# TensorE's second-layer batches: 30 written-out copies or one hardware loop (graph layers on one core)

## The chip, the cores and the metric

The kernel runs on one core of one Trainium2 chip. The metric is the device time of one execution in microseconds (us), from the first to the last instruction with the small parts around them. An execution of the kernel before takes 3408.55 us in the median of three.

## The reference, cut to what matters

Two graph layers over x (32 batches, 512 nodes, 512 features) with one 512 x 512 adjacency matrix:

```python
# layer 0
y = einsum('nm,bmd->bnd', adj, x) @ weight + bias
x = layernorm(x + y)
# layer 1: attention with 8 heads of 64, masked where adj == 0
q, k, v = split(x @ w_qkv)
attn = softmax(where(adj == 0, -inf, q @ k.T * 64 ** -0.5))
o = (attn @ v) @ w_proj + b_proj
x = layernorm(x + o + layernorm(o) * ln_gamma + ln_beta)
```

Everything is float32. Each product is split in a high and a low part (`x_hi`, `x_lo` and so on), and three matmuls make one product: hi x hi, hi x lo, lo x hi.

## The kernel before, in words

The first layer runs from 11 to about 765 us. TensorE's program there has batches 0 and 1 written out and batches 2 to 31 in a hardware loop (`pe.Fori(2, B, 1)`, L370), with 128 matmuls in an iteration: 48 in `y` (L339), 32 transposes in `turn_two` (L231) and 48 in `z` (L352).

The second layer follows. A batch has 16 steps, four for each of four pairs of heads. Step k turns the probabilities of both heads (`turn`, 16 transposes at L816), makes the scores of step k + 3 (`scores`, L800), and fills the time in between with projection matmuls: V of this batch in group 0, the output projection of the batch before in group 1, Q and K of the next batch in groups 2 and 3 (`half_pair`, L849 and L851, always two matmuls of 64 rows that run side by side). The last step of each group has probabilities times V (`attend_v`, L840). A batch has 256 transposes and 608 other matmuls, 864 in all, each with a weight load (PEld) of its own. The waits that matter below are in `ready_to_turn` (L808), one EVENT_SEMAPHORE and one wait at the last fill matmuls ahead of every `turn`, and in `attend_v` (L825). The last thing in a batch is `ready_to_turn` for the next batch with two more matmuls of `attend_v` behind it; the next batch begins with `turn`.

TensorE's program of the second layer is written out: batch 0, then batches 1 to 30 from a Python `for`, then batch 31. On ScalarE, VectorE, GpSimd and SyncE the middle batches of both layers are hardware loops already. ScalarE's batch begins with `pt_hi` of the probabilities just turned (L1020), then come `pt_lo` on VectorE (L1131) and the others.

Of the kernel before, what the change touches and what calls it, by code (L numbers as in the profile page):

```python
# [31 lines left out]
def graph_layers(nc, x, adj, w0, b0, wqkv, wproj, bproj, gamma, beta, out):  # L32
    B, N, D = x.shape
# [18 lines left out]
    with ExitStack() as whole:  # L52
# [483 lines left out]
        with ExitStack() as second:  # L536
# [250 lines left out]
            def _(pe):  # L787
# [100 lines left out]
                def v_matmuls(b, first, count):  # L888
                    for g in range(first, first + count):
                        n, run, (m, s) = g // 24 * 2, g // 12 % 2, divmod(g % 12, 3)  # L890
                        if g % 24 == 0:
                            if isinstance(b, int) and b == 0:
                                pe.wait_ge(qklo_made, 6 + n)
                            elif n == 0:
                                pe.wait_ge(qklo_made, b * 8 + 6)
                            else:
                                pe.wait_ge(ot_summed, b * 8)
                        elif g % 12 == 0:
                            pe.wait_ge(v_half, b * 4 + (n + 2))
                        a, c = ((xt_hi, w_hi), (xt_hi, w_lo), (xt_lo, w_hi))[s]  # L900
                        pieces = half_pair([g_bank[n], g_bank[n + 1]],
                                           [a[:, m, (n + w) * P:(n + w + 1) * P] for w in range(2)],
                                           [c[:, 2, m, :]] * 2, run, g % 12 == 0, g % 12 == 11)
                        if g % 12 == 11:
                            for piece in pieces:
                                piece.then_inc(v_done if run else v_half, 1)
# [91 lines left out]
                v_matmuls(0, 0, sum(EARLY) - 1)  # L998
                ready_to_turn(0, 0)
                v_matmuls(0, sum(EARLY) - 1, 1)  # L1000

                batch(0, last_part=False)
                for b in range(1, B - 1):
                    batch(b)
                batch(B - 1, more=False)
                project(B, 0, 48)
# [276 lines left out]
```

## Time and profile before

| what | value |
|---|---|
| median of 3 executions | 3408.55 us (3407.43 to 3411.8) |
| the profiled execution | 3408.55 us, span 3406.7 us |
| mean granted TensorE clock | 0.989 |
| TensorE busy | 3326.9 us, 98% |
| VectorE busy | 2683.6 us, 79% |
| ScalarE busy | 2211.3 us, 65% |
| GpSimd busy | 1831.5 us, 54% |
| HBM traffic | 81 GB/s over the span |

The span is what lies between the first and the last instruction of the profiled execution; 1.85 us lie around it. Stretches are given in us from the span's start.
### The profile page before, as it was taken

The numbers are of one execution on the slowest core, as the hardware profiler recorded it, in microseconds if no ns is written. First come the engines' busy times: TensorE is split into PE (matmuls) and PEld (weight loads), VectorE is DVE, ScalarE is ACT, GpSimd is POOL, SyncE is SP. The second block draws the span as 40 slices with busy tenths as digits, with TensorE's granted clock in tenths as the row PEclk, the third lists the DMA queues.
The fourth block names the chain that finished last, engine by engine and source line by source line (L and its number), as shares of the span: only waits on it lengthen the run. The fifth ranks groups of instructions, "written<-read, shape, count | busy, mean of one in ns | idle before, by whom it ended". The sixth has DMA issues, their size and how long they took to land.

```text
span 3406.7 us, 87775 instructions
## 1 busy us (share of the span) xinstructions
PE 3326.9 (98%) x31760; PEld 2761.2 (81%) x31760; DVE 2683.6 (79%) x6557; ACT 2211.3 (65%) x4629; POOL 1831.5 (54%) x2559
## 2 busy tenths in 40 slices
PE   7999999998999999999999999999999999999995
PEld 6888888886888888888888888888888888888884
DVE  7666666665788888888888888888888888888886
ACT  4444444434677777777777777777777777777774
POOL 4555555542355555555555555555555555555555
PEclk9999999998999999999999999999999999999997
DMA  5565565562111111111221111111111111122110
GB/s 188 170 197 176 172 194 179 172 189 80 29 54 51 54 51 51 51 51 56 68 67 52 51 51 51 54 51 53 51 51 53 51 51 51 51 67 67 57 38 35
DMA packets 345168, 279.61 MB, mean 82 GB/s; under 512 B 13664, under 2 KB 275808, under 8 KB 344928
## 3 DMA queue, kind: packets, MB, share of 16 engines
q1 hardware_dynamic: 344928, 275.83, 26.6%
q8 instruction: 222, 3.64, 0.5%
q14 instruction: 18, 0.15, 0.0%
HBM read 141.56 MB, written 134.22 MB: 81 GB/s over the span
## 4 chain that ended last, share of the span: by engine, by line
PE 65%; issue 15%; DVE 10%; POOL 9%; ACT 0%; SPq 0%; POOLq 0%; DMA 0%; DVEq 0%
PE bank L849 34%; PE bank L840 14%; PE bank L800 8%; PE bank L816 6%; POOL xb L302 5%; DVE ot L1149 4%; POOL ub L296 4%; DVE pt_lo L1131 3%; DVE probs L1114 2%; PE bank L851 1%; DVE inv_sums L1123 1%; DVE bias_row L1114 0%; PE bank L339 0%; POOL rstd L307 0%; DMA x_lo<-ut_lo 0%
## 5 line engine op out<-in xcount | busy, mean ns | idle before, releaser
L1020 ACT ACTIVATE pt_hi<-bank 128x512 fp32r<-128x512 f32 x1024 | 556.9, 596 | 663.8 <-PE bank L816 648.8
L1013 ACT ACTIVATE probs<-probs,bias_row 128x512 f32<-128x512 f32 x1024 | 733.9, 725 | 16.9 <-DVE bias_row L1114 8.3
L731 POOL TENSOR_SCALAR probs<-probs,inv_sums 128x480 f32<-128x480 f32 (+1 forms) x1024 | 688.9, 686 | 0.0
L1114 DVE CUSTOM_DVE_ANT_0 probs<-bank,mask_bias 128x512 f32<-128x512 f32 x1024 | 661.5, 684 | 8.3 <-PE bank L800 4.1
L1131 DVE TENSOR_TENSOR pt_lo<-bank,pt_hi 128x512 fp32r<-128x512 f32 x1024 | 657.4, 684 | 2.0 <-ACT pt_hi L1020 2.0
L728 POOL TENSOR_TENSOR probs<-probs,inv_sums 128x32 f32<-128x32 f32 x512 | 123.7, 242 | 832.5 <-DVE inv_sums L1123 832.5
L849 PE MATMUL bank<-x_hi,w_hi 64*128 64x512 f32 x1024 | 413.0, 403 | 13.4 <-DMA x_lo<-ut_lo 5.7
L851 PE MATMUL bank<-x_hi,w_hi 64*128 64x512 f32 x1024 | 413.2, 403 | 0.0
L849 PE MATMUL bank<-x_lo,w_hi 64*128 64x512 f32 x1024 | 409.9, 400 | 0.0
L851 PE MATMUL bank<-x_lo,w_hi 64*128 64x512 f32 x1024 | 409.7, 400 | 0.0
L816 PEld LDWEIGHTS bank<-ident,probs 64*128 64x128 f32 x8192 | 338.8, 139 | 74.1 <-POOL probs L731 6.7
L849 PE MATMUL bank<-x_hi,w_lo 64*128 64x512 f32 x1024 | 397.9, 389 | 0.0
L851 PE MATMUL bank<-x_hi,w_lo 64*128 64x512 f32 x1024 | 397.7, 388 | 0.0
L1123 DVE RECIPROCAL inv_sums<-sums 128x2 f32<-128x2 f32 x512 | 83.6, 163 | 350.6 <-PE bank L816 337.7
L816 PE MATMUL bank<-ident,probs 64*128 64x64 f32 x8192 | 339.6, 223 | 7.7 <-DVE pt_lo L1131 5.0
L391 ACT ACTIVATE u<-res,shift,rstd 128x512 f32<-128x512 f32 x128 | 104.5, 817 | 308.4 <-DVE shift L474 308.4
L840 PE MATMUL bank<-pt_hi,v 64*128 64x512 f32 x2048 | 296.4, 404 | 5.2 <-ACT pt_hi L1020 5.1
L749 POOL TENSOR_TENSOR t<-t,gamma_row 128x512 f32<-128x512 f32 x124 | 160.6, 1295 | 233.8 <-ACT t L1049 233.8
L840 PE MATMUL bank<-pt_lo,v 64*128 64x512 f32 x2048 | 280.5, 389 | 0.3
L307 POOL TENSOR_TENSOR rstd<-var_eps,half_neg 128x1 f32<-128x1 f32 x128 | 95.9, 750 | 338.2 <-DVE var_eps L469 338.2
L840 PEld LDWEIGHTS bank<-pt_hi,v 64*128 64x128 f32 x2048 | 208.2, 186 | 49.5 <-issue 34.3
L849 PEld LDWEIGHTS bank<-x_hi,w_hi 64*128 64x128 f32 x1024 | 189.5, 185 | 56.4 <-DVE ot L1149 14.1
(108 smaller groups left out, 10763.6 us busy)
## 6 DMA issues: line engine op xcount, KB each, us to landing
x_in<-in_x_dram SPq DMA_DIRECT2D x32, 1024.0 KB, 5.2
u_beta_rows<-ub SPq DMA_DIRECT2D x32, 1024.0 KB, 4.4
ut_hi<-ut_hi_sb SPq DMA_DIRECT2D x128, 256.0 KB, 4.1
ut_lo<-ut_lo_sb SPq DMA_DIRECT2D x128, 256.0 KB, 3.8
x_hi<-ut_hi SPq DMA_DIRECT2D x128, 256.0 KB, 4.4
x_lo<-ut_lo SPq DMA_DIRECT2D x128, 256.0 KB, 4.7
out_dram<-o SPq DMA_DIRECT2D x128, 256.0 KB, 3.2
ub_row<-u_beta_rows SPq DMA_DIRECT2D x124, 256.0 KB, 2.7
```

What stands on the lines that cost most here:

```text
L302: pool.tensor_tensor(xb[:, j, :], x_in[:, j, :], b0_row[:], ALU.add).then_inc(xb_made, 1)
L731: pool.tensor_scalar(probs[:, k % 2, a, cols], probs[:, k % 2, a, cols], inv_sums[:, k % 4, a:a + 1], 0.0, ALU.mult, ALU.add)\
L749: pool.tensor_tensor(t[:], t[:], gamma_row[:], ALU.mult).then_inc(gamma_done, 1)
L800: last = pe.matmul(s_bank[a][:], l[h, pair, n * P:(n + 1) * P], r[h, pair, :], start=i == 0, stop=i == 2)
L816: last = pe.transpose(t_bank[i][:, cols], probs[h, k % 2, a, m * P:(m + 1) * P], ident[h, h])
L840: last = pe.matmul(o_bank[a][:], w, part[h, a, m, :], start=first and m == 0, stop=end and m == T - 1)
L849: top = pe.matmul(banks[run][:], left[run][TOP], right[run][TOP], start=run == 0 and first, stop=run == 1 and end)
L851: bottom = pe.matmul(banks[1 - run][:], left[1 - run][BOTTOM], right[1 - run][BOTTOM], start=run == 0 and first, stop=run == 1 and end)
L1013: act.activation(probs[:, k % 2, a, :], probs[:, k % 2, a, :], ACT.Exp, bias=bias_row[:, k % 4, a:a + 1], scale=-1.0, accum_out=sums[:, k ...
L1020: act.activation(turned_into(pt_hi, k, i), turned(i), ACT.Copy).then_inc(pthi_made, 1)
L1114: dve.tensor_tensor_reduce(probs[:, k % 2, a, :], s_bank[a][:], mask_bias[:, k % T, :], -SCALE, 3.0e38, ALU.add, ALU.min, bias_row[:, k % ...
L1131: dve.tensor_tensor(turned_into(pt_lo, k, i), turned(i), f32(turned_into(pt_hi, k, i)), ALU.subtract).then_inc(ptlo_made, 1)
```

## The change

TensorE's middle batches of the second layer go from the Python loop into a hardware loop. The loop's body is the same function `batch` with b as a register, so all its waits take their values from registers. Nothing else differs; batch 0 ahead of it and batch 31 behind it stay written out.

```diff
@@ -998,9 +998,8 @@
                 v_matmuls(0, 0, sum(EARLY) - 1)
                 ready_to_turn(0, 0)
                 v_matmuls(0, sum(EARLY) - 1, 1)
-
                 batch(0, last_part=False)
-                for b in range(1, B - 1):
+                with pe.Fori(1, B - 1, 1) as b:
                     batch(b)
                 batch(B - 1, more=False)
                 project(B, 0, 48)
```

## Rows read from the trace of the kernel before

**Rows 1.** The page: span, and TensorE's and the other engines' busy time.
```profile
span 3406.7 us, 87775 instructions
PE 3326.9 (98%) x31760; PEld 2761.2 (81%) x31760; DVE 2683.6 (79%) x6557; ACT 2211.3 (65%) x4629; POOL 1831.5 (54%) x2559
```

**Rows 2.** Busy time by stretch, batches 3 and 30 (stretch, length, engines, clock, DMA share, GB/s).
```profile
1044.00:1124.20 80.20, 79.91 (x866) 66.83 (x864) 67.39 (x172) 59.03 (x128) 44.30 (x68) 1.00 0.18 54
...
3211.20:3291.40 80.20, 79.91 (x866) 66.84 (x864) 67.39 (x172) 59.02 (x128) 44.28 (x68) 1.00 0.18 54
```

**Rows 3.** Waits of TensorE's weight loads (us in total, times, longest).
```profile
PEld bank L840 <- issue: 34.3, 126, 1.5
PEld bank L849 <- DVE ot L1149: 26.8, 124, 0.3
```

**Rows 4.** TensorE's sequencer by line (count, ns min/median/max, first and last start).
```profile
L370 PEldq COMPARE_BRANCH  x30: 76/208/238, 90.3 to 761.5; - x30
...
L332 PEldq ALU_OP  x30: 36/36/39, 60.3 to 738.7; - x30
...
L825 PEldq EVENT_SEMAPHORE  x128: 51/51/51, 817.5 to 3367.2; - x128
```

**Rows 5.** The same, lines 370 and 332 within 113 to 115 us.
```profile
L370 PEldq ALU_OP  x1: 32/32/32, 113.3 to 113.3; - x1
L370 PEldq COMPARE_BRANCH  x1: 213/213/213, 113.4 to 113.4; - x1
...
L332 PEldq ALU_OP  x1: 36/36/36, 113.8 to 113.8; - x1
```

**Rows 6.** Timeline of TensorE's matmuls, 116.8 to 117.6 us (start, length).
```profile
117.15 0.39 PE L352 MATMUL bank<-w_hi,yt_lo 128*128 128x512 f32 x1
117.37 0.39 PE L339 MATMUL bank<-adjt_hi,x_hi 128*128 128x512 f32 x1
```

**Rows 7.** TensorE's sequencer at line 808, 1604 to 1606.2 us.
```profile
L808 PEldq EVENT_SEMAPHORE  x1: 51/51/51, 1605.0 to 1605.0; - x1
```

**Rows 8.** Timelines of TensorE's loads (first row) and matmuls, 1604.6 to 1606.7 us.
```profile
1605.87 0.56 PEld L816 LDWEIGHTS bank<-ident,probs 64*128 64x128 f32 x10
...
1606.10 0.66 PE L816 MATMUL bank<-ident,probs 64*128 64x64 f32 x16
1606.57 0.47 PE L851 MATMUL bank<-w_hi,x_hi 64*128 64x512 f32 x1
```

**Rows 9.** The page, DMA queues: packets, MB, share of 16 engines.
```profile
q8 instruction: 222, 3.64, 0.5%
```

**Rows 10.** DMA queues, 60 to 91 us.
```profile
q8 instruction: 1, 0.02, 0.2%
```

**Rows 11.** DMA queues, 91 to 782 us.
```profile
q1 hardware_dynamic: 159843, 124.99, 57.9%
q14 instruction: 2, 0.02, 0.0%
```

**Rows 12.** DMA queues, 1044 to 3290 us (28 batches of 80.3 us).
```profile
q1 hardware_dynamic: 150528, 117.47, 17.8%
q8 instruction: 192, 3.15, 0.6%
```

**Rows 13.** The page, DMA issues (count, KB each, median us from issue to landing).
```profile
x_lo<-ut_lo SPq DMA_DIRECT2D x128, 256.0 KB, 4.7
...
ub_row<-u_beta_rows SPq DMA_DIRECT2D x124, 256.0 KB, 2.7
```

**Rows 14.** Busy time by stretch at the layers' border, columns as in rows 2.
```profile
772.00:778.00 6.00, 5.91 (x38) 4.48 (x40) 0.00 (x0) 0.00 (x0) 1.11 (x1) 0.76 0.67 229
778.00:784.00 6.00, 3.96 (x48) 3.19 (x46) 2.48 (x4) 2.06 (x4) 0.00 (x0) 1.00 0.56 162
```

**Rows 15.** Timeline of TensorE's matmuls at the same place, with the idle time before.
```profile
771.96 0.79 PE L849 MATMUL bank<-x_hi,w_hi 64*128 64x512 f32 x1 [5.67 <-DMA x_lo<-ut_lo]
...
781.98 0.50 PE L849 MATMUL bank<-x_hi,w_hi 64*128 64x512 f32 x1 [2.04 <-DVE ut_lo_sb L479]
```

## The prediction

> **What bounds the kernel now.** I read the page's head first: TensorE is busy for 98% of the span, VectorE for 79%, and no other engine is near [rows 1]. That alone doesn't say that TensorE is the limit, since matmul ends are modelled. So the second view is the busy time by stretch, one stretch for each batch of the second layer. The reader is to see that batch 3 and batch 30 both take 80.2 us with TensorE busy 79.91 us of it, at full clock, while VectorE works 67.4 us [rows 2]. In this stage TensorE does not wait: what it loses, the kernel loses, and 30 batches of it go through the lines that are changed. The third view is the list of TensorE's waits: the largest are 34.3 us ahead of L840 in 126 times and 26.8 us ahead of L849 in 124 times [rows 3], so about 0.3 and 0.2 us each, four times a batch. There is no large wait in which new work could hide. What can hide it is only the distance by which TensorE's sequencer runs ahead of its matmuls.
>
> **The change, part by part.** The matmuls, their order, their tiles and every semaphore wait stay. The 30 middle batches of TensorE's second-layer program (b = 1 to 30) are no longer written out 30 times but run as one loop body. Three things are new: arithmetic for the wait values, a branch at the end of 29 iterations, and other places from which instructions come. Nothing is moved on another engine or past a DMA queue.
>
> *Arithmetic.* With b in a register each distinct wait value is computed once in a batch and then kept. Counted in the source: 18 values of the form 32b+c, 8 of 16b+c, and some 24 with 4b, 8b and 128b or with b+1 in place of b, so about 50 instructions (my count, not a row). The first layer's loop is already of this kind, and there one such instruction lasts 32 to 39 ns [rows 4, 5], and the step from the counter's increment to the first arithmetic of the next iteration, with branch and all, is 0.5 us (113.3 to 113.8) [rows 5]. So I price one at about 0.1 us of the sequencer, 5 us in a batch. What can the sequencer bear? 16 transposes and their 16 weight loads pass in 1606.57 - 1606.10 = 0.47 us [rows 8], which is 15 ns for an instruction; a batch has 864 matmuls and as many loads, so it needs at least 26 us, with the arithmetic 31 us, out of 80.3 us. On average it is idle more than half of the time. Locally the cover is the lead: in the first layer the increment stands at 113.3 and the first matmul of the next iteration at 117.37, directly on the one before it at 117.15 [rows 5, 6]; the 8 arithmetic instructions of each iteration there cost nothing. In the second layer the sequencer often has just been released by a wait, so the lead is smaller. Most new arithmetic stands directly ahead of a wait, where the sequencer would be held anyway. I take 0. From below: some event semaphores (51 ns each) are replaced by an arithmetic instruction (32 to 39 ns) that carries the wait [rows 4]; four a batch are at L825, in the waits of L840, so 4 x 0.015 x 30 = 2 us can be gained. From above: where a fill begins right behind a burst of transposes (8 places in a batch) all of the 0.1 us may show: 8 x 0.1 x 30 = 24 us.
>
> *The branch when the code is at hand.* At the batch's end the last event semaphore of L808 passes at 1605.0, two matmuls are still behind it, and the first transposes' weights are loaded at 1605.87 [rows 7, 8]. The semaphore with these two matmuls is about 0.1 us, increment, branch and head another 0.5 us [rows 5], together until 1605.6. So 0.25 us of cover are left, and the branch costs nothing as long as its target is there. If the cover were gone it would cost up to 0.5 us x 29 = 15 us.
>
> *Where the code comes from.* This decides. The queue view shows instruction fetches as packets of their own: 222 on q8, 3.64 MB, so 16.4 KB each [rows 9]. In 28 written-out batches of the second layer q8 moves 192 of them [rows 12]. 864 x 2 instructions and 26 event semaphores a batch give 28 x 1754 = 49,100 instructions; 3.15 MB over that is 64 bytes each, and 49,100 / 192 = 256 for a fetch. So TensorE's code streams in, in blocks of 256, one for each block run through, and now it is always there in time. The first layer's loop has 128 matmuls, 128 loads and 10 others, 266 instructions, so at least two blocks; its last fetch falls in the stretch before 91 us and from 91 to 782 us q8 does not appear at all [rows 10, 11]. So two blocks are kept over a taken branch. The new body has 1728 + about 50 + some 16 left event semaphores + counter and branch = about 1797 instructions, 7.0 blocks; it begins somewhere within a block, so it touches eight, and the block behind it is fetched ahead as well. Whether eight or nine blocks are kept no row shows; the rows show two. I take it that they are not, and that the loop's first block has gone when the branch asks for it, once in each of 29 iterations. The others follow in order and are fetched ahead as today.
>
> On this the Trainium skill is a second voice. Its page "Advanced Engine Details and Errata", section "ISA Cache", gives 128 KB for TensorE in lines of 16 KB: by that estimate eight blocks, one fewer than body and fetch ahead want. Its page "Runtime: NRT & Kernel Launch", section "Instruction fetch mechanics", says that a taken branch to code outside a window of two pages waits for a DMA; taken to the letter with the block fetched ahead, the first layer's loop should fetch again in each iteration, and the trace shows that it does not [rows 11].
>
> *Price of a missing block.* No row shows such a stall. Nearest is the fastest small transfer, `ub_row`, 256 KB over 16 engines, so 16 KB on each like a block here: 2.7 us from issue to landing [rows 13]. Less the cover of 0.25 us: 2.45 us for an iteration. From below: the packet alone, 0.6% of 16 x 2246 us / 192 = 1.1 us [rows 12], less cover 0.85 us, x 29 = 25 us. From above: `x_lo`, 4.7 us [rows 13], less cover 4.45 us, x 29 = 129 us. I take `ub_row`, because the fetch is as large for each engine and the queues are busy for only 18% here [rows 12]. During the stall the other engines finish what they have and then wait for the next transposes, so nothing of it comes back: ScalarE's first work of the batch is pt_hi of those transposes, and VectorE and GpSimd follow it.
>
> Sum: 0 (arithmetic) + 0 (branch) + 29 x 2.45 = +71 us. The profiled execution took 3408.55 us, which is the median of the three runs as well, so the forecast is 3479 us.
>
> **The rivals.** *The loop fits (same).* If the first block is kept, only hidden costs are left: 3408.55 + 0 to 6 = about 3410 us. For it: the first layer's loop shows that blocks are kept; the body is under one block too large at most. Against it: 7.0 blocks and one ahead is far more than the two shown.
>
> *It fits, but the arithmetic shows (slower by less).* 24 us as above, 3433 us. For it: the lead in the second layer is 0.9 us at the batch's end [rows 7, 8] against 3.9 us in the first [rows 5, 6]. Against it: 31 of 80.3 us.
>
> *Faster.* The loop fits and the idle time ahead of L840 shrinks. It is 34.3 us [rows 3], so 32 us is the bound for 30 batches, and 3377 us the time; it decides for faster only if over 6.8 us of it, 0.06 us of each of 120 waits, goes, while an exchanged event semaphore gives 0.015 us. Taking the 0.6% of q8 from the DMA engines gives nothing, since TensorE waits for no transfer in this stage [rows 3].
>
> *The clock falls too.* After a gap of 5.7 us at the layers' border TensorE's clock went to half: 0.76 over the 6 us behind it; a gap of 2.0 us ahead of 781.98 left it at 1.00 [rows 14, 15]. A stall of 2.45 us is nearer to the second. If the clock fell each time as there, 0.24 x 6 = 1.4 us more would be lost, 29 x 1.4 = 42 us: 3521 us.
>
> **How the numbers follow.** A change under 0.2% (6.8 us) can't be told from none here. First block missing: 0.70, 3434 to 3538 us, likeliest 3479. Clock as well: 0.04. Fits and costs nothing: 0.14. Fits, arithmetic shows: 0.06. Faster: 0.06. So faster 0.06, same 0.14, slower 0.80. The range goes from 3406 us, which takes in most of "same", to 3538 us; left out are the faster case, the clock, and tails, some 0.15.
>
> **What would show it.** Right: q8 falls from 222 to between 60 and 260 packets (some 12 ahead of the loop and 15 behind, and one or two to eight for each iteration); one TensorE gap of 2 to 3 us just ahead of the first transposes (L816) of each of 29 batches, with the branch as the last thing before it; batches of about 82.7 us, all else as before. The loop fits: about 35 q8 packets, batches of 80.3 us. Arithmetic: many gaps of 0.1 us behind transposes, none at the batch's border. Clock: values under 1.00 inside the loop. The forecast is wrong if blocks are kept, and its size if a fetch takes anything but 2.7 us or if more than one block is late in an iteration.

## The result, and the profile after

The changed kernel takes 3519.1 us in the median of four executions (3515.13 to 3522.16), the kernel before beside it 3410.06 us (3407.43 to 3411.8). The ratio is 1.0322, 95% interval 1.031 to 1.0335: slower by 109 us, or 3.8 us for each of the 29 taken branches. The forecast was 3479 us, in a range of 3406 to 3538 us. The sign is as forecast and the time lies in the range, but of the loss only two thirds (71 us) had been worked out.

The page's head and the queue row of the changed kernel, to be read beside [rows 1] and [rows 9]:

```profile
span 3516.7 us, 89066 instructions
...
PE 3358.9 (96%) x31760; PEld 2823.5 (80%) x31760; DVE 2684.0 (76%) x6557; ACT 2211.1 (63%) x4629; POOL 1830.8 (52%) x2559
...
q8 instruction: 285, 4.67, 0.5%
```

The matmuls are the same. There are 1291 more instructions: 47 of arithmetic, a MOVE and a branch in each iteration, less 6 event semaphores. TensorE's share is down from 98% to 96%. The code fetches are up from 222 to 285, although TensorE's program is now about a ninth as long (24 fetches read it once, below). The waits of TensorE's weight loads, beside [rows 3], show a new first row:

```profile
PEld bank L816 <- issue: 95.8, 38, 3.5
PEld bank L840 <- issue: 34.0, 126, 1.5
PEld bank L849 <- DVE ot L1148: 21.4, 95, 0.3
```

The loads of the transposes (L816) stood idle for 95.8 us, released by nothing that an engine did ("issue"); in the kernel before it was 4.5 us, in 8 times. In the matmuls' own list it is one gap for each taken branch, 2.7 us on average:

```profile
PE bank L816 <- issue: 79.6, 29, 3.1
```

The old wait at L840 is as it was; the one at L849 is smaller, 21.4 us against 26.8 us. TensorE's sequencer at the loop's own line, beside [rows 4] (count, ns min/median/max, first and last start):

```profile
L1002 PEldq MOVE  x31: 29/37/38, 887.4 to 3324.1; - x31
L1002 PEldq ALU_OP  x30: 32/32/32, 967.8 to 3403.5; - x30
L1002 PEldq COMPARE_BRANCH  x30: 82/3544/3943, 967.9 to 3403.6; - x30
```

The branch that lasts 208 ns in the first layer lasts 3544 ns here; the one of 82 ns is the last, which is not taken. One batch border in the timeline of TensorE's matmuls (start, length, idle before), and the branch within it, beside [rows 7, 8]:

```profile
1051.94 1.09 PE L840 MATMUL bank<-pt_lo,v 64*128 64x512 f32 x8
1055.73 0.71 PE L816 MATMUL bank<-ident,probs 64*128 64x64 f32 x16 [2.70 <-issue]
```

```profile
L1002 PEldq COMPARE_BRANCH  x1: 3516/3516/3516, 1052.1 to 1052.1; - x1
L1002 PEldq MOVE  x1: 38/38/38, 1055.6 to 1055.6; - x1
```

Between a `pt_lo` matmul and the transposes TensorE stands still, and the head's first instruction comes at 1055.6, directly when the branch ends. Last, the busy time by stretch, to be read as [rows 2]: a batch, the next batch, and the first 3.4 us of each behind its stall.

```profile
1055.70:1139.90 84.20, 81.52 (x864) 69.21 (x864) 67.47 (x172) 59.03 (x128) 44.30 (x68) 0.98 0.18 52
1139.90:1223.20 83.30, 80.19 (x866) 66.85 (x866) 67.35 (x172) 59.03 (x128) 44.23 (x68) 1.00 0.18 52
...
1056.50:1059.90 3.40, 3.40 (x18) 3.14 (x17) 3.37 (x9) 3.33 (x7) 2.07 (x4) 0.50 0.02 5
1139.90:1143.30 3.40, 3.34 (x41) 3.19 (x43) 2.59 (x8) 2.51 (x5) 2.08 (x4) 1.00 0.02 5
```

The two batches have the same work. The first ran 3.4 us at 0.50, the lower of the clock's two levels (1.2 and 2.4 GHz), shortly behind the stall. The second stayed at 1.00. From first transposes to first transposes they last 84.23 and 83.23 us. Of all 29 such intervals in the loop, 11 last 82.8 to 83.5 us (mean 83.11) and 18 last 84.2 to 84.9 us (mean 84.54); before, the mean was 80.27 us.

### The profile page after: what moved, and what is told of

Same layout as the page of the kernel before. It is cut to its first block, busy times and chain, and to the rows that moved or that the text cites. A ratio compares the mean times of both kernels' runs of the same rounds, so it can differ in the third digit from the quotient of the medians.

```text
span 3516.7 us, 89066 instructions
## 1 busy us (share of the span) xinstructions
PE 3358.9 (96%) x31760; PEld 2823.5 (80%) x31760; DVE 2684.0 (76%) x6557; ACT 2211.1 (63%) x4629; POOL 1830.8 (52%) x2559
## 4 chain that ended last, share of the span: by engine, by line
PE 64%; issue 17%; DVE 10%; POOL 8%; ACT 0%; SPq 0%; POOLq 0%; DMA 0%; DVEq 0%
PE bank L849 31%; PE bank L840 14%; PE bank L800 8%; PE bank L816 6%; POOL xb L302 4%; PE bank L851 4%; DVE ot L1148 4%; POOL ub L296 4%; DVE pt_lo L1130 3%; DVE probs L1113 2%; DVE inv_sums L1122 0%; DVE bias_row L1113 0%; PE bank L339 0%; POOL rstd L307 0%; DMA x_lo<-ut_lo 0%
## 5 line engine op out<-in xcount | busy, mean ns | idle before, releaser
L816 PEld LDWEIGHTS bank<-ident,probs 64*128 64x128 f32 x8192 | 344.2, 140 | 155.7 <-issue 95.8
L816 PE MATMUL bank<-ident,probs 64*128 64x64 f32 x8192 | 344.8, 223 | 87.2 <-issue 79.6
L849 PE MATMUL bank<-x_hi,w_hi 64*128 64x512 f32 x1024 | 413.5, 404 | 13.1 <-DMA x_lo<-ut_lo 5.5
L849 PE MATMUL bank<-x_lo,w_hi 64*128 64x512 f32 x1024 | 409.9, 400 | 0.0
L849 PE MATMUL bank<-x_hi,w_lo 64*128 64x512 f32 x1024 | 398.4, 389 | 0.0
L840 PE MATMUL bank<-pt_hi,v 64*128 64x512 f32 x2048 | 297.3, 405 | 5.2 <-ACT pt_hi L1019 5.1
L840 PE MATMUL bank<-pt_lo,v 64*128 64x512 f32 x2048 | 279.6, 388 | 0.3
L840 PEld LDWEIGHTS bank<-pt_hi,v 64*128 64x128 f32 x2048 | 208.8, 187 | 50.1 <-issue 34.0
L849 PEld LDWEIGHTS bank<-x_hi,w_hi 64*128 64x128 f32 x1024 | 189.9, 185 | 54.6 <-DVE ot L1148 14.0
```

Of the source, the lines that this page charges most:

```text
L816: last = pe.transpose(t_bank[i][:, cols], probs[h, k % 2, a, m * P:(m + 1) * P], ident[h, h])
L840: last = pe.matmul(o_bank[a][:], w, part[h, a, m, :], start=first and m == 0, stop=end and m == T - 1)
L849: top = pe.matmul(banks[run][:], left[run][TOP], right[run][TOP], start=run == 0 and first, stop=run == 1 and end)
```

## The experiments

Six of the eight runs change only the loop's line or its body. The two with bare loops leave the whole computation out. The kernel before ran beside them, at 3405.36 us in the first four runs and at 3405.75 us in the others.

**Bare loops of ten sizes.** The whole computation is left out; TensorE runs ten loops one after the other, and the output is zeros. The sixth and seventh:

```diff
...
+                with nc.Fori(0, ROUNDS, 1, engines=bass.OrderedEngineSet([pe.engine]), head_slot={pe.engine: 0}) as b:
+                    some(894, 64)
+                with nc.Fori(0, ROUNDS, 1, engines=bass.OrderedEngineSet([pe.engine]), head_slot={pe.engine: 0}) as b:
+                    some(898, 64)
...
```

Here `head_slot` says at which place of a block of 256 instructions the loop's first one lies, and `some(n, 64)` is n matmuls, each with its weight load; two more instructions make the loop.

> A kernel that leaves the whole computation out: TensorE runs ten hardware loops of six iterations each, of matmuls with 64 columns and nothing else. Bodies are 702, 958, 1214, 1470, 1726, 1790, 1798, 1726, 2042 and 2202 instructions; all begin at a block's start but the eighth, which begins in the middle of one, so they touch 3, 4, 5, 6, 7, 7, 8, 8, 8 and 9 blocks of 256. Theory (the store holds eight blocks and one is fetched ahead): taken branches last 0.2 us in the first six loops and over 3 us in the last four, and the first six fetch nothing after their first iteration. Rival 1 (fewer blocks are kept, say four): the branch is already long from 1214 instructions on. Rival 2 (all eight can be used): 1798, 1726 in the middle and 2042 are short too and only 2202 is long; then something else than the body's size made the branch long in the changed kernel.

Measured, the branch's row for each loop, in the order of the expectation (7 rows of each: one on entry, five taken, one not taken):

```profile
L73 PEldq COMPARE_BRANCH  x7: 76/208/315, 3.5 to 448.2; - x7
L75 PEldq COMPARE_BRANCH  x7: 76/208/295, 448.4 to 1060.0; - x7
L77 PEldq COMPARE_BRANCH  x7: 76/208/305, 1060.3 to 1835.7; - x7
L79 PEldq COMPARE_BRANCH  x7: 76/208/290, 1836.0 to 2775.2; - x7
L81 PEldq COMPARE_BRANCH  x7: 76/208/290, 2775.5 to 3878.6; - x7
L83 PEldq COMPARE_BRANCH  x7: 76/208/290, 3878.8 to 5022.9; - x7
L85 PEldq COMPARE_BRANCH  x7: 79/3566/3778, 5023.1 to 6172.5; - x7
L87 PEldq COMPARE_BRANCH  x7: 79/3747/3928, 6172.7 to 7276.7; - x7
L89 PEldq COMPARE_BRANCH  x7: 79/3422/3862, 7276.9 to 8582.5; - x7
L91 PEldq COMPARE_BRANCH  x7: 79/3582/3867, 8582.8 to 9991.0; - x7
```

This is the theory's pattern, and both rivals are out: all five taken branches are short in the first six loops, and all five are long (3.4 to 3.9 us) in the last four. The edge lies between 1790 and 1798 instructions, between seven and eight blocks; and 1726 instructions are short from a block's start (L81) and long from its middle (L87). What counts is how many blocks the body touches. The queue rows of the loops with 1790 and 1798 instructions:

```profile
q8 instruction: 7, 0.11, 0.0%
```

```profile
q8 instruction: 53, 0.87, 0.3%
```

Seven fetches in all against 53. Of the 53, 45 belong to the five misses, nine for each: once the first block is missing, all the others are fetched again as well, and so is the block behind them.

**Two batches in a body.**

```diff
-                with pe.Fori(1, B - 1, 1) as b:
-                    batch(b)
+                with pe.Fori(1, B - 1, 2) as b:
+                    batch(b)
+                    batch(b + 1)
```

> The loop's body is two batches, so 14 taken branches in place of 28 or 29, and the wait arithmetic of each batch stays. Theory (the lost time lies at the branch): half of the 109 us goes, about 3462 us; the gap at each remaining branch stays near 3 us. Rival (the arithmetic or register waits cost it): the time stays at 3519 us.

3464.22 us, ratio 1.0179 (1.0162 to 1.0196): 59 us over the kernel before with 14 taken branches, 4.2 us for each, while the arithmetic stays once in every batch. The rival is out. The price of one branch is a little higher than the 3.8 us of the changed kernel, because the clock fell behind 11 of the 14 stalls and three times stayed at 0.50 for 6.8 us in place of 3.4 us. Batches entered through the branch and batches that follow in line alternate in this kernel; the stall lies in the interval ahead of the entered one:

```profile
1049.30:1130.50 81.20, 80.97 (x862) 70.84 (x864) 67.47 (x172) 59.03 (x128) 44.28 (x68) 0.98 0.18 53
1130.50:1213.90 83.40, 80.36 (x868) 67.56 (x866) 67.42 (x172) 59.03 (x128) 44.32 (x68) 1.00 0.17 52
```

**The branch announced.**

```diff
-                with pe.Fori(1, B - 1, 1) as b:
+                with nc.Fori(1, B - 1, 1, engines=bass.OrderedEngineSet([pe.engine]), hint_back_edge=True) as b:
```

> The changed kernel with a branch hint at the top of each iteration that names the loop's first instruction as the place to go on. Theory (the branch waits for code that is fetched only when it is asked for, about 3 us): the block is fetched ahead, the branch is short, 3410 to 3430 us. Rival (the hint is set 80 us and eight blocks too early and is lost, or the stall is no fetch): 3519 us.

3405.25 us, ratio 1.0003 (0.9993 to 1.0013), better than the 3410 to 3430 us expected. The whole loss is gone with one instruction more in the body:

```profile
L1002 PEldq BRANCH_PREFETCH_HINT  x30: 31/31/50, 885.1 to 3208.5; - x30
L1002 PEldq ALU_OP  x30: 32/32/32, 965.4 to 3288.2; - x30
L1002 PEldq COMPARE_BRANCH  x30: 87/223/253, 965.5 to 3288.3; - x30
```

Its queue row in the page:

```profile
q8 instruction: 24, 0.39, 0.0%
```

The expected way was another, too: I had thought that the hint would fetch the first block in time. But 24 fetches are those of a program read once, and within the loop none falls after its first iteration. In the changed kernel's first iteration the eighth block's fetch begins 14.7 us ahead of the branch and the ninth's 5.4 us ahead; with the hint the last one begins 14.6 us ahead, and none follows. So with the hint the ninth block isn't asked for, and then all eight blocks of the body stay.

**The loop's head at a block's start.**

```diff
-                with pe.Fori(1, B - 1, 1) as b:
+                with nc.Fori(1, B - 1, 1, engines=bass.OrderedEngineSet([pe.engine]),
+                             head_slot={pe.engine: 0}) as b:
```

> The changed kernel with the loop's first instruction at the start of a block of 256. The body of 1797 instructions then touches eight blocks, the last with 5 instructions only. Theory (eight kept, one fetched ahead): still one block too many in name, but the branch comes at once after the last block is entered; if the fetch ahead only takes the first block's place once it has run, the branch may still find it: either 3410 or 3519 us, by 0.6 to 0.4 for 3519. Rival (the head's place doesn't matter): 3519 us.

3404.99 us, ratio 1.0004 (0.9995 to 1.0014), branches of 208 ns, 24 fetches. I had given 3519 us the better chance; the other way came in. Two batches of it:

```profile
1048.50:1128.60 80.10, 80.01 (x866) 69.70 (x864) 67.42 (x172) 58.98 (x128) 44.16 (x68) 1.00 0.19 52
1128.60:1208.70 80.10, 79.97 (x866) 69.09 (x865) 67.39 (x172) 58.98 (x128) 44.13 (x68) 1.00 0.18 52
```

With all the register arithmetic and the branch in it, a batch lasts 80.10 us here on average, against 80.27 us before. The arithmetic is not what made it shorter: with the same arithmetic in it, a batch lasts 80.26 us in the run at place 8 and 80.10 us in the run at place 24.

**The head at place 64**, the same edit with 64.

> The loop's first instruction at place 64 of its block, so the body's 1797 instructions touch eight blocks and the last 69 of them lie in the eighth. Theory (eight blocks are kept; entering the eighth asks for a ninth, which takes the first one's place before the branch comes; at place 0 the branch came 5 instructions after the border, too soon for that): 3515 to 3520 us, gaps of about 3.1 us. Rival (any choice of place helps, because it changes how the loop is entered): 3405 us.

3516.57 us, ratio 1.0323 (1.0306 to 1.034), 286 fetches, as expected. The way in is the same as at place 0, so the rival is out and the theory stands:

```profile
L1002 PEldq COMPARE_BRANCH  x31: 83/3474/3897, 883.5 to 3401.6; - x31
```

**The head at places 8 and 24**, a single execution of each.

> Place 8: 13 instructions in the eighth block. The semaphore wait of L808, two matmuls with their loads and the counter lie behind the border. Theory: if the ninth block is asked for as soon as the eighth is entered, 3515 us; if it takes some instructions or a time under about 1 us, still 3405 us. I expect the long branch, 0.6 to 0.4.

> Place 24: 29 instructions, about 1.5 us of work, in the eighth block. Theory: the ninth block is asked for before the branch, 3515 us. Rival: as at place 0, 3405 us.

3417.27 us and 3410.45 us. Both have exactly one long branch, the first taken one at place 8 and the second at place 24, and short ones behind it, with 33 fetches, so nine more than at place 0. The miss cost 2.7 us at place 24 and 4.6 us at place 8, where the clock fell behind it. The rest of the distance between the two times lies in the batches, 80.26 us each at place 8 and 80.10 us at place 24, and no run shows why they differ.

```profile
L1002 PEldq COMPARE_BRANCH  x31: 76/208/3817, 886.8 to 3299.3; - x31
```

```profile
L1002 PEldq COMPARE_BRANCH  x31: 76/208/3322, 888.4 to 3294.6; - x31
```

My expectation for place 8 (long, 3515 us) is wrong in the steady state, and so is that for place 24.

**Bare loops at the edge**, again with the computation left out. Only the numbers of matmuls and the places differ from the run of ten sizes; the first loop, with 1792 instructions:

```diff
...
+                with nc.Fori(0, ROUNDS, 1, engines=bass.OrderedEngineSet([pe.engine]), head_slot={pe.engine: 0}) as b:
+                    some(895, 64)
...
```

> Ten bare loops as in the run of ten sizes, the whole computation left out, close to the edge: bodies of 1792, 1794, 1796, 1798, 1802 and 1810 instructions from a block's start, then 1790 instructions from places 4, 8, 16 and 64. So 0, 2, 4, 6, 10, 18, 2, 6, 14 and 62 instructions lie in the eighth block. Theory (the border decides, with a lag of a few instructions): short branches up to 2 or 4 instructions behind the border, long ones from 6 on, no matter whether the body's length or its place makes them. Rival (the length decides): all four bodies of 1790 are short.

```profile
L73 PEldq COMPARE_BRANCH  x7: 76/208/317, 3.5 to 1145.8; - x7
L75 PEldq COMPARE_BRANCH  x7: 76/218/4748, 1146.0 to 2293.9; - x7
L77 PEldq COMPARE_BRANCH  x7: 76/228/3800, 2294.2 to 3442.3; - x7
L79 PEldq COMPARE_BRANCH  x7: 79/3566/3866, 3442.7 to 4592.2; - x7
...
L85 PEldq COMPARE_BRANCH  x7: 76/407/4820, 6902.1 to 8048.9; - x7
L87 PEldq COMPARE_BRANCH  x7: 79/3366/3781, 8049.1 to 9193.3; - x7
```

1792 instructions (L73) never miss. With 2 or 4 instructions in the eighth block (L75, L77; L85 reaches the same by its place) short and long branches mix: 1, 2 and 3 of the five taken ones are long. From 6 on (L79, L87 and the four loops not shown) all taken ones are long, 3.3 to 3.9 us. So the body's length and its place act alike, as the theory had it, and the rival is out. But the edge is not as sharp as expected, since 2 and 4 instructions were to be short each time.

## Why the prediction was right or wrong, point by point

**TensorE sets the pace of this stage** was right: what it lost at the border appears in full, batch by batch, in the kernel's time.

**The arithmetic at 0** was right, and is shown by the kernels at place 0 and with the hint, which have all of it and run at 1.0004 and 1.0003. The body was put at about 1797 instructions, and in the trace it has 1797. That it fits so well is luck in part: there are 47 arithmetic instructions, the counter's among them, in place of some 50, and 20 event semaphores in place of 16. The rival with 24 us of it is out.

**The branch at 0 when the code is at hand** was right by the same two kernels.

**The first block has gone when the branch asks for it** was right in its kind: eight blocks are kept, seven of a body can be used, since entering one asks for the next. What I had from the trace showed two kept blocks only; nothing in it told a store of eight from one of nine, and the bare loops put the edge where it is. The estimate from the Trainium skill's "Advanced Engine Details and Errata", section "ISA Cache" (128 KB in lines of 16 KB, so eight blocks) agrees: 1790 instructions are short and 1798 long. By the window of two pages in the Trainium skill's "Runtime: NRT & Kernel Launch", section "Instruction fetch mechanics", the loops of 702 to 1790 instructions would have stalled too. Their taken branches lasted 208 ns, so here the measurement decides against it. **The others are fetched ahead as today** held for their time, since TensorE has a gap over 0.6 us only at the border. It did not hold for their number: 261 fetches between the first and the last branch are nine for each iteration, where one or two to eight were expected. So the sign of "q8 falls to between 60 and 260 packets" did not come; it rose to 285.

**The price of a missing block** is the step that failed in size: 2.7 us from `ub_row`'s landing against 3544 ns for the branch, of which 208 ns are there without a miss, so 3.3 us. Over the 29 taken branches the fetch begins 0.9 to 1.6 us after the branch's start and lasts 0.9 to 1.5 us, and the branch ends 1.3 to 1.5 us after that. What passes in this last part no run shows, and `ub_row`'s time to landing did not stand for it. **The cover of 0.25 us** was somewhat small: batches without a fall of the clock last 83.11 us against 80.27 us, so 2.85 us of the 3.3 us show and some 0.5 us are covered.

**The clock stays up** is the other wrong term. It was put beside the forecast as a rival with 0.04, from one gap of 2.0 us that left it at 1.00. Behind gaps of 2.5 to 3.1 us it fell in 18 of 29 batches, and a batch with a fall is 1.4 us longer. That was the price that the rival gave (1.4 us), though only for 18 of them. So neither case as worded came in; it was a longer stall and a part of the falls together. That the time lies within 2 us of the rival's 3521 us is chance: its stall was too short and its falls too many. The prediction also says that its range leaves the clock's case out, but 3521 us lies below the upper end of 3538 us, which came from `x_lo`'s 4.7 us. The sum as measured:

| term | forecast | measured |
|---|---|---|
| stall, 29 times | 2.45 us, 71 us | 2.85 us, 83 us |
| clock | 0 (rival: 29 x 1.4 = 42 us) | 18 x 1.4 = 25 us |
| arithmetic and branch | 0 | 0 |
| sum | 71 us | 108 us of 109 us |

**What stays open.** Why bodies with 13 and 29 instructions in the eighth block miss once and never again. In the iterations behind the one miss the ninth block is no longer asked for at all, though the code is the same, while the bare loops miss each time from 6 instructions on, and the kernel does with 69. (In the changed kernel some 140 lie there, an estimate from the trace: so many start between the ninth block's fetch, 5.4 us ahead of the branch, and the branch.) A border passed shortly ahead of the branch matters (a ninth block whose fetch began 1.2 to 1.4 us ahead of the branch led to the miss in both), but no run holds the time fixed and changes the count, so whether time or count decides is not settled. Open, too, is why the clock fell behind 18 stalls and not behind the other 11. The gap's length does not decide it: the clock fell behind one of 2.50 us and not behind one of 3.02 us.

## What to carry to other kernels

A hardware loop on TensorE showed no cost here where its body, counted from the start of the block of 256 instructions in which it begins, stayed within seven blocks. With 69 instructions or more in the eighth it cost 3.8 us for each taken branch. Count the instructions (two for a matmul, one for each distinct wait value) before a loop takes the place of written-out code, and look at the code fetches and at the length of COMPARE_BRANCH in the trace behind it. For this body, just over the edge, announcing the branch or placing the head brought back all of the time; but that gave only the time of the written-out kernel, not a better one.

## What the runs showed of the hardware that was not expected

- Written-out code streams in at no cost that shows: 222 fetches and 24 fetches give the same time (ratio 1.0003, 0.9993 to 1.0013).
- One missing block makes all blocks of the body be fetched again: nine fetches for each miss, not two.
- The hint does not bring the first block back early; with it the block behind the body is not asked for, and eight blocks stay without any fetch.
- When the fetch for the ninth block began just after the branch (0.7 us, in the bare loops), both fetches ran at once, took 1.6 to 1.9 us in place of 0.9 to 1.5, and the branch took 4.7 to 4.8 us.
